# Re-ordering the set-up of a fused graph network layer: who rounds the first v, conv1 in parts, biases early in PSUM, sums by adding transfers

### Which function is being tuned?

```python
h  = relu(layernorm(x))                      # x: (64, 128, 128)
# the layer, on h:
c  = relu(bn1(conv1(h)))                     # 1x1 convolution over the features
x_conv = relu(bn2(conv2(c)) + h)             # 17 taps along the nodes, padding 8
s  = h @ w_se.T + b_se                       # 3 numbers for each node
A  = exp(-|s_n - s_m|^2) * adj
msg   = relu(h @ w_msg.T + b_msg)
x_nmp = A @ msg
gi = concat(x_conv, x_nmp) @ w_ih.T + b_ih ; gh = h @ w_hh.T + b_hh
r, z = sigmoid(gi_r + gh_r), sigmoid(gi_z + gh_z)
out = x + (1 - z) * tanh(gi_n + r * gh_n) + z * h
```

### Which lines change?

- `v_hi` of the first v is rounded by VectorE with a copy, no longer by ScalarE.
- The first group's conv1 is issued by `conv1_first`: high weights by `h_hi` and low weights by `h_hi` as soon as `h_hi` is there, high weights by `h_lo` last. The results go to banks 0 and 2 (before: 0 and 7), the transposes to 6 and 7 (before: 6 and 3).
- The three matmuls that put the biases of the first group's messages into PSUM banks 3 to 5 stand right behind conv1, before the dummy matmuls, of which there are 1 and 2 (before: 1, 3 and 5).
- The sum `fab[:, :, 0]` is formed as `fab[:, :, 1]` was: a transfer loads one term, and a GpSimd transfer with `accum_op=add` adds the other. VectorE's `tensor_tensor` for it is gone. Both loads stand before that of the gate weights.
- VectorE does `v_low_b(0, 0)` and both `level2_b` before `lot_low(2)`.

```diff
--- before.py
+++ after.py
@@ -152,7 +152,8 @@
         xt_landed = [sem(f"xt_landed{i}") for i in range(3)]
         rows_stored, col_landed = sem("rows_stored"), sem("col_landed")
         out_stored = [sem(f"out_stored{c}") for c in range(NCH)]
-        pair_landed, pair_summed = sem("pair_landed"), sem("pair_summed")
+        pair_landed = [sem(f"pair_landed{r}") for r in range(2)]
+        pair_summed = [sem(f"pair_summed{r}") for r in range(2)]
         out_filled = sem("out_filled")
         out_added = [sem(f"out_added{c}") for c in range(NCH)]
 
@@ -306,8 +307,9 @@
             sp.dma_start(w_a[:], w_in).then_inc(wa_landed, 16)
             sp.dma_start(w2[:, 0:8, :], w_conv[:, 0:8, :]).then_inc(w2a_landed, 16)
             sp.dma_start(w2[:, 8:TAPS, :], w_conv[:, 8:TAPS, :]).then_inc(w2b_landed, 16)
+            for r in range(2):
+                sp.dma_start(fab[:, :, r, :], pairs[:, :, r, :]).then_inc(pair_landed[r], 16)
             sp.dma_start(wg, w_gate).then_inc(wg_landed, 16)
-            sp.dma_start(fab[:, :, 1, :], pairs[:, :, 1, :]).then_inc(pair_landed, 16)
             sp.dma_start(bias[:], bias_in).then_inc(bias_landed, 16)
             sp.dma_start(mask[:], adj_t[0]).then_inc(mask_landed, 16)
 
@@ -455,8 +457,9 @@
             pool.wait_ge(row_ready, 4)
             pool.wait_ge(pool_par, 8)
             pool.tensor_tensor(row[32:33, :], row_raw[32:33, :], row_hi[32:33, :], ALU.subtract).then_inc(row_split, 1)
-            pool.wait_ge(pair_landed, 16)
-            pool.dma_start(fab[:, :, 1, :], pairs[:, :, 3, :], accum_op=ALU.add).then_inc(pair_summed, 16)
+            for r in range(2):
+                pool.wait_ge(pair_landed[r], 16)
+                pool.dma_start(fab[:, :, r, :], pairs[:, :, r + 2, :], accum_op=ALU.add).then_inc(pair_summed[r], 16)
             pool.wait_ge(row_split, 3)
             pool.memset(right_rows[:].bitcast(F32), 0.0).then_inc(zeros_set, 1)
             ln_scale_first(2)
@@ -487,11 +490,11 @@
                 elif n == 2:
                     act.wait_ge(sums_ready, 3)
                 elif n == 5:
-                    act.wait_ge(sums_ready, 4)
+                    act.wait_ge(pair_summed[0], 16)
                 elif n == 6:
                     act.wait_ge(w2a_landed, 16)
                 elif n == 8:
-                    act.wait_ge(pair_summed, 16)
+                    act.wait_ge(pair_summed[1], 16)
                 elif n == 11:
                     act.wait_ge(wg_landed, 16)
                 act.activation(wt_hi[:, first:first + count, :], source, ACT.Copy).then_inc(wt_hi_ready, 1)
@@ -508,12 +511,12 @@
                     last.then_inc(hn_ready, NCH)
 
             def h_rows_first():
-                for c, src in ((0, 6), (1, 3)):
+                for c, src in ((0, 6), (1, 7)):
                     act.wait_ge(ht_ps, c + 1)
                     act.activation(h_hi[0][:, cols(c)], bank(src), ACT.Relu).then_inc(h_hi_first, 1)
 
             def hf_rows_first():
-                for c, src in ((0, 6), (1, 3)):
+                for c, src in ((0, 6), (1, 7)):
 
                     act.wait_ge(h_lo_ready, c + 1)
                     act.activation(hf[0][:, cols(c)], bank(src), ACT.Relu).then_inc(hf_ready, 1)
@@ -725,17 +728,16 @@
             act.wait_ge(pool_par, 5)
             act.wait_ge(pads_set, 2)
             conv1_rows(0, 0, 0)
-            conv1_rows(0, 1, 7)
+            conv1_rows(0, 1, 2)
             lot_high(2)
             act.wait_ge(pads_set, 6)
-            v_high_b(0, 0)
             hf_rows_first()
             lot_high(3)
             v_high_b(0, 1)
             lot_high(4)
             act.wait_ge(row_split, 3)
             by_graphs(0, 0, 6)
-            by_graphs(0, 1, 3)
+            by_graphs(0, 1, 7)
             lot_high(5)
             v_high_u(0, 0)
             m_shared(0, 0)
@@ -1161,19 +1163,19 @@
             dve.wait_ge(w2a_landed, 16)
             dve.tensor_tensor(fb[:, 0:4, :], w2[:, 0:8:2, :], w2[:, 1:8:2, :], ALU.add).then_inc(sums_ready, 1)
             h_low_first(0, 6)
-            h_low_first(1, 3)
+            h_low_first(1, 7)
             dve.wait_ge(w2b_landed, 16)
             dve.tensor_tensor(fb[:, 4:8, :], w2[:, 8:16:2, :], w2[:, 9:16:2, :], ALU.add).then_inc(sums_ready, 1)
             dve.wait_ge(sums_ready, 2)
             dve.tensor_tensor(fbb, fb[:, 0:8:2, :], fb[:, 1:8:2, :], ALU.add).then_inc(sums_ready, 1)
+            dve.wait_ge(pads_set, 6)
+            dve.wait_ge(c_ready, NCH)
+            dve.tensor_copy(v_hi[:, 0, 1:1 + VN, :], cp[:, every(3, VN, 4), :]).then_inc(v_hib_ready, 1)
             lot_low(1)
-            raw = w2[:, 0:16, :].rearrange("p (k r) c -> p r k c", r=4)
-            dve.tensor_tensor(fabk[:, 0], raw[:, 0], raw[:, 2], ALU.add).then_inc(sums_ready, 1)
-            lot_low(2)
-            dve.wait_ge(pads_set, 6)
             v_low_b(0, 0)
             level2_b(0, 0)
             level2_b(0, 1)
+            lot_low(2)
             lot_low(3)
             v_low_b(0, 1)
             lot_low(4)
@@ -1364,18 +1366,33 @@
                 three(bank(dst), CONV1, h_hi[g % 2][:, cols(c)], h_lo[g % 2][:, cols(c)], True,
                       True).then_inc(conv1_ps, 1)
 
+            def conv1_first(c, dst):
+
+                h, low = h_hi[0][:, cols(c)], h_lo[0][:, cols(c)]
+                pe.wait_ge(h_hi_first, c + 1)
+                pe.wait_ge(wt_hi_ready, 1)
+                pe.matmul(bank(dst), wt_hi[:, CONV1, :], h, start=True, stop=False)
+                pe.wait_ge(wt_lo_ready, 1)
+                pe.matmul(bank(dst), wt_lo[:, CONV1, :], h, start=False, stop=False)
+                pe.wait_ge(h_lo_ready, c + 1)
+                pe.matmul(bank(dst), wt_hi[:, CONV1, :], low, start=False, stop=True).then_inc(conv1_ps, 1)
+
+            COUNTS = (3, 3, 2)
+
+            def message_biases(first):
+                for k, count in enumerate(COUNTS):
+                    pe.matmul(ps[:, first + k, 0:count * MW], ones[:], row[:, 0:count * MW], start=True, stop=False)
+
             def messages(g, first=0):
 
                 pe.wait_ge(c_ready, NCH * g + (NCH if g > BY_TRANSPOSE + 1 else 1))
                 pe.wait_ge(hg_ready, NCH * g + NCH)
                 upto(pe, y_ready, 7 * g)
-                counts = (3, 3, 2)
                 biased = g <= BY_MATMUL
-                if biased:
-                    for k, count in enumerate(counts):
-                        pe.matmul(ps[:, first + k, 0:count * MW], ones[:], row[:, 0:count * MW], start=True,
-                                  stop=False)
-                for k, count in enumerate(counts):
+
+                if g and biased:
+                    message_biases(first)
+                for k, count in enumerate(COUNTS):
                     for i in range(count):
                         last = pe.matmul(ps[:, first + k, i * MW:(i + 1) * MW], hg[:, 3 * k + i, :], w_a[:, P:P + MW],
                                          start=not biased, stop=not biased or i == count - 1)
@@ -1582,24 +1599,23 @@
 
             def keep_busy(count):
                 for _ in range(count):
-                    pe.matmul(bank(4), idle[:, 0:P], idle[:], start=True, stop=True)
+                    pe.matmul(bank(1), idle[:, 0:P], idle[:], start=True, stop=True)
 
             pe.wait_ge(idle_set, 1)
             keep_busy(16)
             pe.wait_ge(ident_ready, 1)
             h_transpose(0, 0, 6)
             keep_busy(1)
-            h_transpose(0, 1, 3)
-            keep_busy(3)
-            pe.wait_ge(wt_lo_ready, 1)
-            conv1(0, 0, 0)
-            conv1(0, 1, 7)
-            keep_busy(5)
+            h_transpose(0, 1, 7)
+            conv1_first(0, 0)
+            conv1_first(1, 2)
+            pe.wait_ge(row_split, 3)
+            pe.wait_ge(row_ready, 4)
+            message_biases(3)
+            keep_busy(2)
             sub_conv_first(0)
             sub_conv_first(1)
             sub_conv_first(2)
-            pe.wait_ge(row_split, 3)
-            pe.wait_ge(row_ready, 4)
             messages(0, 3)
             sub_conv_first(3)
             sub_conv_first(4)
```

### Where does the old version spend its time?

One profiled execution on the slowest core, in us unless ns is written; L12 is line 12 of the kernel. 1 busy time (PEld: TensorE's weight loads), 2 busy tenths in 40 slices (PEclk: granted clock), 3 DMA queues, 4 the chain that ended last, 5 costly groups with the idle time before them and its releaser, 6 DMA issues.

```text
span 279.8 us, 5233 instructions
## 1 busy us (share of the span) xinstructions
PE 272.6 (97%) x1806; PEld 246.6 (88%) x1806; DVE 244.4 (87%) x550; ACT 163.9 (59%) x276; POOL 64.7 (23%) x126
## 2 busy tenths in 40 slices
PE   7999999999999999999999999999999999999993
PEld 6699977999889988899889998899888998899883
DVE  6999988998999889987999989988999887984666
ACT  3798458737654667526764467537674276541563
POOL 7800020930216002520206102430026100340000
PEclk9999999999999999999999999999999999999999
DMA  7910405665243554273642635464440604053002
GB/s 241 311 25 0 150 4 157 211 128 184 77 151 57 109 184 132 97 99 101 225 152 28 114 108 179 150 82 118 150 149 10 105 16 150 2 61 61 2 0 75
DMA packets 19741, 30.47 MB, mean 109 GB/s; under 512 B 9746, under 2 KB 13588, under 8 KB 18836
## 3 DMA queue, kind: packets, MB, share of 16 engines
q1 hardware_dynamic: 17024, 26.21, 28.6%
q0 software_dynamic: 2544, 3.93, 10.6%
q10 hardware_dynamic: 148, 0.01, 0.0%
HBM read 25.11 MB, written 8.70 MB: 121 GB/s over the span
## 4 chain that ended last, share of the span: by engine, by line
PE 90%; DVE 5%; ACT 2%; issue 1%; POOL 1%; DVEq 0%; ACTq 0%
PE ps L1327 24%; PE ps L1329 24%; PE ps L1328 23%; PE ps L1380 5%; PE ps L1423 4%; PE ps L1585 3%; PE ps L1446 2%; PE ps L1452 1%; PE ps L1455 1%; PE ps L1401 1%; ACT cp L554 1%; POOL rstd L417 1%; DVE stats L843 1%; DVE n_lo L1047 0%; PE ps L1376 0%
## 5 line engine op out<-in xcount | busy, mean ns | idle before, releaser
L1329 PE MATMUL ps<-v_hi,wt_lo 128*128 128x256 f32 x280 | 78.8, 281 | 0.0
L1327 PE MATMUL ps<-v_hi,wt_hi 128*128 128x256 f32 x280 | 78.7, 281 | 0.0
L1328 PE MATMUL ps<-v_lo,wt_hi 128*128 128x256 f32 x280 | 78.6, 281 | 0.0
L1327 PEld LDWEIGHTS ps<-v_hi,wt_hi 128*128 128x128 f32 x280 | 52.7, 188 | 0.6
L1328 PEld LDWEIGHTS ps<-v_lo,wt_hi 128*128 128x128 f32 x280 | 52.7, 188 | 0.6
L1329 PEld LDWEIGHTS ps<-v_hi,wt_lo 128*128 128x128 f32 x280 | 52.6, 188 | 0.0
L423 POOL TENSOR_TENSOR scale<-vpe,neg_half 128x8 f32<-128x8 f32 x6 | 10.6, 1768 | 84.6 <-DVE scale L860 84.6
L591 ACT ACTIVATE mbs<-ps,par 128x256 f32<-128x256 f32 x24 | 12.0, 501 | 29.7 <-DVE y L986 17.6
L1327 PE MATMUL ps<-h_hi,wt_hi 128*128 128x512 f32 (+1 forms) x67 | 26.7, 398 | 0.3 <-DVE h_lo L895 0.3
L1329 PE MATMUL ps<-h_hi,wt_lo 128*128 128x512 f32 (+1 forms) x67 | 25.8, 384 | 0.0
L1328 PE MATMUL ps<-h_lo,wt_hi 128*128 128x512 f32 (+1 forms) x67 | 25.7, 384 | 0.0
(11 more groups left out here) (171 smaller groups left out, 637.9 us busy)
## 6 DMA issues: line engine op xcount, KB each, us to landing
w<-ln_rows SPq DMA_DIRECT2D x6, 1024.0 KB, 4.6
mask<-adj_t SPq DMA_DIRECT2D x8, 512.0 KB, 3.6
out<-x_t SPq DMA_DIRECT2D x7, 512.0 KB, 5.1
out<-gate POOLq DMA_DIRECT2D x14, 256.0 KB, 4.2
xin<-x_nm SPq DMA_DIRECT2D x6, 512.0 KB, 4.2
xt<-x_t SPq DMA_DIRECT2D x6, 512.0 KB, 4.0
slot_rows<-turned SPq DMA_DIRECT2D x24, 32.0 KB, 3.0
rows<-slot_rows SPq DMA_DIRECT2D x6, 128.0 KB, 2.5
```

Source lines behind the costliest of these rows:

```text
L1327: pe.matmul(dst, wt_hi[:, blk, :], hi, start=start, stop=False)
L1328: pe.matmul(dst, wt_hi[:, blk, :], lo, start=False, stop=False)
L1329: return pe.matmul(dst, wt_lo[:, blk, :], hi, start=False, stop=stop)
```

### How long did it take before?

| | before |
|---|---|
| median of 3 runs | 281.51 us (281.49 to 281.79) |
| profiled execution, its own time | 281.62 us |
| its span in the trace | 279.8 us |
| TensorE (PE) busy | 272.6 us, 97% |
| weight load (PEld) busy | 246.6 us, 88% |
| VectorE (DVE) busy | 244.4 us, 87% |
| ScalarE (ACT) busy | 163.9 us, 59% |
| GpSimd (POOL) busy | 64.7 us, 23% |
| chain that ended last | PE 90%, DVE 5%, ACT 2% |
| granted TensorE clock | 1.00 |

### What happened to the run time?

New time over old: 0.9971, so close to no change.

| | before | after |
|---|---|---|
| median | 281.60 us (22 runs) | 280.69 us (22 runs) |
| ratio, 95% interval | | 0.9971 (0.9964 to 0.9979) |
| span of the profiled execution | 279.8 us | 279.0 us |
| its own time | 281.62 us | 280.81 us |

The change makes the kernel faster by 0.29%, about 0.8 us (0.6 to 1.0); the medians differ by 0.91.

What follows compares the result with a forecast made beforehand. TensorE, almost unbroken from 13.42 to 31.4, was taken to limit, with VectorE hardly idle. VectorE's 0.3 to 0.4 us plus 0.30 idle moves the masking about 0.6; 0.65 us was taken, giving 280.85 us, range 280.3 to 281.5.

Steps and rivals of the forecast that it cites:

- The first sub-convolution starts about 0.55 us earlier, by conv1 in parts and a shorter ScalarE chain: In set-up, conv1's evictions end near 11.8 and the first matmul starts near 12.85 instead of 13.42, about 0.55 us earlier.
- `lot_low(2)` behind the second level gives 0.2 back, 0.35 us is left: First sub-convolution: low weights end near 14.6, its products want them at 14.3; 0.2 us given back, leaving 0.35.
- The early biases give TensorE 0.48, so it is about 0.8 ahead at the messages: Three bias matmuls, 0.48 us at 19.10, move into earlier idle time; TensorE about 0.8 us ahead at the messages.
- VectorE comes only 0.3 to 0.4 earlier: Set-up: VectorE loses a sum of 0.69 us and gains a copy of about 0.35, so comes 0.3 to 0.4 earlier.
- With the 0.30 us of idle time ahead of the masking it moves by about 0.6: At the masking, VectorE's earlier arrival and its 0.30 us of idle time before it move it by about 0.6 us.
- The rest is TensorE's and carries the gain to the end: After set-up TensorE limits the rest, so a gain of 0.65 us carries to the end.
- The strongest way to the other side: Set-up: adding transfers queue with larger loads, a lot comes a microsecond or more late, ScalarE waits; about 282.2 us; slower 0.08.

### Why was the prediction right, and where a term was too small?

**The main cause.** VectorE's list reached the `v_lo` which the first group's fifth sub-convolution needs 0.55 us earlier, counted from the arrival of the first input (18.44 us in place of 18.99), and the way from there to the masking became 0.31 us shorter (7.03 in place of 7.34), because the messages' biases no longer cost TensorE 0.48 us there. Together 0.86 us; the masking starts at 28.84 in place of 29.75, and the span is 0.8 shorter. With any one of three parts of the change undone, the 0.55 is gone in full and the 0.31 stays: 19.02 us with the sum back on VectorE (281.43 us), 18.97 with the first v back on ScalarE (281.20 us), 18.99 with the first group's conv1 issued whole again, its three products behind `h_lo` (281.23 us). With the biases' matmuls back at the messages it is the 0.31 that is gone and the 0.55 that stays (281.22 us). The changed kernel took 280.69 us, the kernel before 281.60.

**Why three parts share one gain.** Up to the masking the two vector engines and TensorE hand each other short pieces, each in the order of its own list. From 12.1 us on, the kernel before had VectorE form the sum in 0.69 us and then the low rest of weight lot 2 (`lot_low(2)`), at 13.04 though the sum ended at 12.95, because ScalarE's half of that lot ended at 13.00. The rest of lot 3 started at 14.84 in the same way, right behind ScalarE's half (14.17 + 0.64), which stood in ScalarE's list behind the rounding of the first v. In a full stretch, a row of 0.69 us is followed after some 0.61 and one of 0.43 after 0.34; by that measure each of the two waits was about 0.17 us.

By starting points VectorE needed 4.64 us from `lot_low(1)` (12.06) to `u` (16.70), and 4.01 us from the copy (12.09) to `u` (16.10) after. The difference, 0.63, is the sum (0.61, as far as from the sum at 11.45 to the next row at 12.06) plus waits for ScalarE, less the copy (0.34, from 12.09 to 12.43): so 0.36 us of waits went too. Of the 0.63, 0.09 is lost again ahead of the copy, which follows the row before it (11.39) after 0.70 us and not after 0.61; what held it there was not followed. That leaves the 0.55.

The parts can't be added up. With the sum back on VectorE the copy costs about as much (0.34 us) as the waits had (0.36): 4.60 us from copy to `u`, against the 4.64 of before. With the first v back on ScalarE, VectorE idled 0.88 us for it; with the first group's conv1 issued whole again, 0.72 us for conv1's result `cp`. But with conv1 in parts and the early biases alone, and the first v, the sum and the order as before, VectorE still came 0.21 us earlier: the wait ahead of `lot_low(2)` is gone there (12.22 to 12.83, 0.61 us behind the row before), the one ahead of lot 3 is not. Whether the whole 0.55 also needs `lot_low(2)` behind the second level was not tried.

The Trainium skill, "Trainium Architecture — The Big Picture", section "Inside one NeuronCore", says that each engine has its own instruction stream, and that the engines synchronize only through semaphores. The traces agree: while VectorE idled 0.88 us for ScalarE's rounding of the first v, the rows behind `v_lo` in its list, the differences `vtb`, read `cp` alone, which was there at 12.06, and they too started only at 13.60.

**Step by step.**

- *The first sub-convolution starts about 0.55 us earlier, by conv1 in parts and a shorter ScalarE chain.* Right: 13.42 to 12.80, of which 0.05 is the input's arrival.
- *`lot_low(2)` behind the second level gives 0.2 back, 0.35 us is left.* Right in kind, too large (and its own figures, 14.6 against 14.3, make 0.3): the low weights' products had waited 0.15 us when they started at 14.40, and the second sub-convolution started at 15.09 in place of 15.59, 0.50 earlier. The lot was done at 14.35 (13.66 + 0.69), sooner than the 14.6 that was reckoned: from the copy on, VectorE's rows followed each other without a wait.
- *The early biases give TensorE 0.48, so it is about 0.8 ahead at the messages.* The biases' part is right, the sum was 1.08, by the term above and the third sub-convolution (17.53 to 16.93, 0.60 earlier).
- *VectorE comes only 0.3 to 0.4 earlier.* This is the term that was mis-sized: 0.60 by the rows (16.70 to 16.10, and still 22.41 to 21.81), 0.55 from the input's arrival. It was reckoned as sum less copy, 0.69 less 0.35, by durations; by starting points that is 0.27 (0.61 less 0.34). The 0.36 us in which VectorE waited for ScalarE, ahead of the low rests of lots 2 and 3, were left out; as gaps they hardly show (0.09 us ahead of `lot_low(2)`, 0.07 ahead of lot 3's), and the list of waits names neither.
- *With the 0.30 us of idle time ahead of the masking it moves by about 0.6.* The rule was right, its size followed the step before: 0.60 and 0.30 make 0.90, and the masking moved by 0.91. With the biases back at the messages the 0.30 is idle again. The two limits now meet: VectorE's last row ends at 28.86 (28.18 + 0.68) and ScalarE's exponent at 28.81 (27.78 + 1.03).
- *The rest is TensorE's and carries the gain to the end.* Nearly, in the profiled executions: the lead was 0.91 us at the masking, 0.95 at the second group's `n_lo` (68.90 to 67.95), and 0.82 at the third group's (104.02 to 103.20), where it stayed, with 0.80 at the last (264.20 to 263.40). The 0.14 in between went at one place, where TensorE's weight load for the third group's distances waited for the transfer of `rows` (row below); in the kernel before no such wait stands there. This wait differs from execution to execution: in the profiled one with conv1 in parts and the early biases alone, it was 0.41 us at the same place, and with the biases back at the messages 0.78 us in the sixth group, in an execution of 281.83 us, where the median was 281.22. So an earlier start of TensorE can be lost again at a transfer that does not come earlier with it; how often that happens was not counted.

```profile
96.66 0.30 PEld L1418 LDWEIGHTS ps<-right_rows,rows 128*128 128x128 f32 x2 [0.18 <-DMA rows<-slot_rows]
```

- *The strongest way to the other side: the adding transfers come late and ScalarE stands behind them.* It did not come about in the changed kernel: lot 5 was rounded at 16.14 and ScalarE's next wait was for `u`, 0.69 us. But it is near: with conv1 whole again, lot 5 waited 0.74 us for the first adding transfer, and only because `u` was late as well did it cost nothing to speak of.

The forecast was 280.85 us, the measured time 280.69. The forecast gain was 0.65 us, and 0.91 came by the medians, 0.8 by the ratio: one step, VectorE's share, was 0.2 to 0.26 us too small. That the time itself came out only 0.16 us from the forecast is in part luck: the forecast counted down from 281.51, the median of three runs, and over 22 runs the kernel before takes 281.60.

### What carries over to other kernels?

Where several engines work through fixed lists that feed each other, reckon an engine's gain from start to start of its rows, not from durations: a work item taken out also takes with it the short waits around it, and one left in the wrong list keeps them. Try the parts of such a change both ways, each undone and each alone: here undoing any one of three cost the whole 0.55 us, and yet conv1 in parts (with the early biases) brought 0.21 of it without the other two. And how early the first engine starts is no measure: with the sum back on VectorE the first sub-convolution started 0.5 us earlier than before the change, and VectorE reached the place that counts no sooner. Read the place where that engine next waits for the full one.

### What did the runs show of the hardware?

- A VectorE copy of 264 fp32 elements a partition, read in strided pieces and rounded on the way, took 0.43 us, as long as the subtraction with two inputs of the same size (0.42 us). The Trainium skill, "VectorE: DVE Perf Modes", section "The perf-mode tier table", has fp32 copies from SBUF at twice the rate of a two-input operation; this copy shows nothing of that, so for it the measurement decides. Whether the strides or the rounded output keep it from it was not tried.
- VectorE's rows in line overlap: the copy is reported from 12.09 for 0.43 us, and the next row starts at 12.43; the sum of 0.69 us is followed after 0.61. In such a stretch the durations over-state what an operation costs by 0.08 to 0.09 us each. The Trainium skill, same page, section "The DRAIN you can't avoid", says that the next operation waits for the pipe to empty, but that one which is not held starts earlier; the trace agrees with the latter by these 0.08 to 0.09 us, and the copy itself, 0.70 us behind the start of a row of 0.69, did not overlap.
- An adding transfer of 256 KB, issued at 10.82 by GpSimd, took 4.6 us to land in the kernel before. In the three kernels that have one of them in set-up it took 4.5 to 4.7 us; in the five that have two, the median of both was 4.8 to 6.3 us (5.4 in the changed kernel).
